# Turning the quantized activations one slot later in a GRU, attention, Runge-Kutta and FFN kernel

## The edit

TensorE issues the four transposes of `qx8` in slot 10 instead of slot 9: behind the matmuls of the stage in slot 10 and the mix behind them, and no longer between the mix of slot 9 and the last part of the down product (`down(i, 3)`), which stands in slot 9. TensorE has no other FFN work in slot 10. All other engines keep their order and their waits.

```diff
@@ -791,7 +791,7 @@
 
                 i = tile(0)
                 if i is not None:
-                    if k == 9:
+                    if k == 10:
                         pe.wait_ge(f_q8, i + 1)
                         for c in range(NC):
                             mm = pe.transpose(ps[:, 6, 0:2 * P].bitcast(BF16)[:, c * P:(c + 1) * P], qx8[:, c * P:(c + 1) * P], id_b)
```

## The program it belongs to

```python
def _derivative(q, p, drive, coupling, bias):
    i_couple = jnp.tanh(q) @ coupling.T
    dq = q - q ** 3 / 3.0 - p + drive + i_couple + bias
    dp = EPSILON * (q + ALPHA - BETA * p)
    return (dq, dp)
...
def _rk4_step(q, p, drive, coupling, bias):
    dq1, dp1 = _derivative(q, p, drive, coupling, bias)
    dq2, dp2 = _derivative(q + 0.5 * DT * dq1, p + 0.5 * DT * dp1, drive, coupling, bias)
    dq3, dp3 = _derivative(q + 0.5 * DT * dq2, p + 0.5 * DT * dp2, drive, coupling, bias)
    dq4, dp4 = _derivative(q + DT * dq3, p + DT * dp3, drive, coupling, bias)
...
qx, sx, sc = _reorder_quantize_x(xf, up_reorder_index)
g = _qlinear(qx, sx, sc, w_gate, up_reorder_index, out_idx=down_reorder_index)
u = _qlinear(qx, sx, sc, w_up, up_reorder_index, out_idx=down_reorder_index)
t = jax.nn.silu(g) * u
qt, st, sct = _reorder_quantize_x(t, down_reorder_index)
y = _qlinear(qt, st, sct, w_down, down_reorder_index)
```

## Baseline

| | before |
|---|---|
| median of the runs | 1658.5 us |
| the profiled execution | 1660.21 us, span 1658.4 us |
| granted TensorE clock, mean | 0.977 of full speed; 1.00 from 1200 to 1600 us |
| busy, share of the span | PE 90%, VectorE 66%, ScalarE 35%, GpSimd 23% |
| chain that ended last | PE 66%, VectorE 16%, issue 6%, ScalarE 6% |

### Profiler output for the unedited kernel

How to read it: one execution, slowest core, us unless ns; L and a number is a source line. 1 busy time by engine, 2 the same in 40 slices (tenths; PEclk the granted TensorE clock), 3 DMA queues, 4 the chain that set the end, 5 groups by cost and what they waited for, 6 DMA issues and landing times.

```text
span 1658.4 us, 46047 instructions
## 1 busy us (share of the span) xinstructions
PE 1497.7 (90%) x16582; PEld 930.0 (56%) x16623; DVE 1095.9 (66%) x3369; ACT 587.5 (35%) x1902; POOL 382.2 (23%) x554
## 2 busy tenths in 40 slices
PE   5999899996889999999999998788899999899984
PEld 1333333333765757676675754566666666666662
DVE  2898743333765747575755731578888888888885
ACT  2555443332021020202011020455555555555552
POOL 0222010000000000000000000245565555656554
PEclk9999999997999999999999998999999999999997
DMA  8332210003200000000000015001111111111111
GB/s 306 87 85 64 84 29 13 11 13 153 15 1 7 19 23 2 25 0 25 0 25 6 19 28 192 25 21 31 33 43 38 40 35 32 35 32 43 38 36 32
DMA packets 89105, 72.39 MB, mean 44 GB/s; under 512 B 30888, under 2 KB 81240, under 8 KB 88024
## 3 DMA queue, kind: packets, MB, share of 16 engines
q1 hardware_dynamic: 69976, 61.54, 12.4%
q0 software_dynamic: 1760, 5.77, 1.2%
q10 hardware_dynamic: 17312, 4.33, 1.1%
HBM read 54.65 MB, written 16.94 MB: 43 GB/s over the span
## 4 chain that ended last, share of the span: by engine, by line
PE 66%; DVE 16%; issue 6%; ACT 6%; DMA 2%; POOL 2%; SPq 1%; DVEq 0%; POOLq 0%; ACTq 0%
PE ps L667 13%; PE ps L657 13%; PE ps L762 11%; PE ps L601 9%; PE ps L593 5%; PE ps L701 3%; PE ps L725 3%; ACT mem L966 2%; PE ps L752 2%; DVE mem L1315 2%; DVE mem L1273 2%; ACT ps L958 2%; DMA mem<-in_xT 1%; PE ps L776 1%; PE ps L678 1%
## 5 line engine op out<-in xcount | busy, mean ns | idle before, releaser
L762 PE MATMUL ps<-mem 128*32 128x128 f32 x8192 | 280.2, 278 | 67.6 <-ACT mem L966 64.7
L762 PEld LDWEIGHTS ps<-mem 128*32 128x32 f32 x8192 | 212.5, 110 | 142.2 <-ACT mem L966 97.3
L657 PE MATMUL ps<-mem 128*128 128x512 f32 x512 | 224.6, 592 | 0.0
L667 PE MATMUL ps<-mem 128*128 128x256 f32 x1024 | 222.3, 379 | 0.0
L667 PEld LDWEIGHTS ps<-mem 128*128 128x128 f32 x1024 | 193.9, 190 | 26.0
L518 POOL TENSOR_TENSOR mem<-mem 128x128 f32<-128x128 f32 x64 | 30.8, 481 | 733.2 <-ACT mem L961 733.1
L593 PE MATMUL ps<-mem 128*32 128x384 f32 x2048 | 182.4, 498 | 8.0 <-DMA mem<-in_xT 8.0
L601 PE MATMUL ps<-mem 128*32 128x384 f32 x2048 | 178.2, 489 | 7.6 <-DVE mem L1123 3.4
L933 ACT ACTIVATE mem<-mem 128x512 f32<-128x512 f32 x32 | 19.7, 630 | 391.5 <-DVE mem L1213 391.5
L657 PEld LDWEIGHTS ps<-mem 128*128 128x128 f32 x512 | 95.6, 190 | 109.7 <-issue 109.3
L966 ACT ACTIVATE mem<-mem 128x64 f32<-128x64 f32 x512 | 102.9, 248 | 116.2 <-DVE mem L1273 116.2
(11 more groups left out here) (141 smaller groups left out, 2132.4 us busy)
## 6 DMA issues: line engine op xcount, KB each, us to landing
mem<-x_scr SPq DMA_DIRECT2D x128, 64.0 KB, 1.8
mem<-in_xT SPq DMA_DIRECT2D x64, 64.0 KB, 1.8
mem<-in_Wq SPq DMA_DIRECT2D x1, 4096.0 KB
mem<-in_Wo SPq DMA_DIRECT2D x1, 4096.0 KB, 22.5
mem<-in_x SPq DMA_DIRECT2D x16, 256.0 KB, 2.7
x_scr<-mem SPq DMA_DIRECT2D x32, 128.0 KB, 2.3
q_scr<-mem SPq DMA_DIRECT2D x64, 64.0 KB, 1.6
mem<-q_scr SPq DMA_DIRECT2D x64, 64.0 KB, 1.9
```

Source lines behind the costliest of these rows:

```text
L657: mm = pe.matmul(ps[:, 6 + pr, :], aoT[:, h, pr * P:pr * P + P], wo[:, h, :], start=(h == 0), stop=(h == HEADS - 1))
L667: mm = pe.matmul(ps[:, h % Q_BANKS, 0:BLK], wq[:, c, h * DH:(h + 1) * DH], xnb[:, c, :], start=(c == 0), stop=(c == NC - 1))
L762: mm = pe.matmul(ps[32 * j:32 * j + 32, st % 2, 0:P], thT[:, c, :], ct[:, c, j * P:(j + 1) * P], start=False, stop=(c == NC - 1), skip_gro ...
```

## Expected

The prediction took the single chain of Runge-Kutta stages to bound the kernel. It added 15 x 1.02 = 15.3 us, and some tenths for early groups, to the kernel before: 1674.0 us, range 1668.5 to 1678.0 us.

## Measured

Change in run time: +0.77%.

| | before | after |
|---|---|---|
| median of the runs | 1658.43 us (1656.18 to 1660.21, 4 runs) | 1669.74 us (1669.64 to 1674.33, 4 runs) |
| the profiled execution | 1660.21 us, span 1658.4 us | 1672.12 us, span 1670.2 us |
| ratio | | 1.0077, 95% interval 1.0063 to 1.0089 |
| one group in the steady part | 36.28 to 36.29 us | 37.26 to 37.28 us |
| granted clock, mean | 0.977 | 0.980 |

A forecast was written before the change was run, and what follows sets the result against it.

The forecast's parts named there:

- Removing the transposes from slot nine gains almost nothing: Slot nine, TensorE: 0.22 us of transposes leave, stage ten starts about 0.14 us earlier, but VectorE ends that stage.
- The wait and the copy, 1.02 us a group: Slot ten, ScalarE: copy awaits late transposes ahead of square and tanh; stage eleven's matmuls near 1309.88 instead of 1308.86 us.
- Behind it everything shifts alike: After stage eleven's delayed square: update, weights and the rest shift equally, so nothing of the 1.02 us is given back.
- The early groups lose some tenths more: Early groups, slot ten: without the 0.75 us L1388, stage eleven would be ready slightly earlier, so they lose some tenths more.
- The sum: Fifteen groups with integration stages: 15 x 1.02 = 15.3 us, plus some tenths in early groups; 1674.0 us predicted.
- The strongest way to the other side: Slot ten: copy does not hold the tanh; earlier last down product saves 0.28 us a group, 1654.3 us; chance faster 0.03.

The follow-up runs named there:

- those of the second: The unaltered changed kernel timed again against the kernel before, in more runs on one chip: 1671.52 us against 1655.71 us, ratio 1.0091.

## Afterwards

### Why the prediction was right

- **The main cause.** The kernel's last part runs in groups of 16 slots. In each slot every engine first does its part of one stage of the integrator (tanh on ScalarE, matmuls on TensorE, an update and a transpose on VectorE), and then a piece of FFN work. ScalarE runs its program in order, and its copy of the transposed activations stands in slot ten, ahead of the square and the tanh of stage eleven. With the transposes moved behind stage ten and its mix, the copy cannot start until 1313.01 us, although the state that the tanh needs was ready for the square at about 1312.43. The square starts at 1313.50, and the group is 37.27 us long instead of 36.29. That 0.98 us, in fifteen groups, is the slowdown. Moving ScalarE's copy behind that tanh as well, with TensorE's order as changed, gave it all back: groups of 36.21 us, and a time of 1654.4 us against 1655.96 of the kernel before in that comparison. The Trainium skill has the same picture of the queues in "PSUM — Partial Sum Buffer", section "Engine vs sequencer instructions": those of ScalarE, VectorE and GpSimd are strict first-in, first-out. The trace agrees: the square and the tanh stand behind a copy that is held until 1313.01 us, 0.58 us after the square could have started.

- **Removing the transposes from slot nine gains almost nothing: right, with a small misreading.** The prediction said that stage ten would start about 0.14 us earlier and end when it did, because VectorE is what ends it. The matmuls of stage ten start 0.27 us behind VectorE's instruction L1306 instead of 0.42 (1310.80 - 1310.53 against 1306.73 - 1306.31), so 0.15 us earlier, and from L1306 to the update of the state, L1315, it is 1.59 us instead of 1.63. Of the 0.15 us only 0.04 arrives. In the kernel before, TensorE and VectorE ended the stage nearly together. The chain in the profile goes over VectorE, but TensorE was later by these 0.04 us: the update starts 1.21 us behind the first matmul of stage ten (1307.94 - 1306.73), as in stage eleven, where the trace says that it waited for the matmuls (1310.08 - 1308.86 = 1.22). In the changed kernel it is 1.32 us (1312.12 - 1310.80), and the update starts 0.67 us behind VectorE's FFN instruction L1388 instead of 0.71. In the steady groups that is 0.67 in all five traces with the transposes in slot ten, and 0.71 in both with them in slot nine.

- **The wait and the copy, 1.02 us a group: right, and nearly in size.** The prediction put the copy 0.95 us behind the start of the update, the square 1.43 and the matmuls 1.94. Measured were 0.89, 1.38 and 1.88. The sum in the group is -0.04 us (slot ten), +0.96 (from the update to the matmuls of stage eleven, 1.88 instead of 0.92), and +0.07 from the update of stage eleven to the matmuls of the next stage (1.11 us instead of 1.04), 0.99 where the group lost 0.98. Runs priced the wait and the copy each. Cutting the copy from 512 to 128 columns shortened the group by 0.32 us, the copy's own 0.60 - 0.28. Letting the transposes end 0.76 us sooner, ahead of the mix, shortened it by 0.76 us. For an ACTIVATE with immediate scale and bias the Trainium skill ("ScalarE: Activation LUTs", section "What ACT_TABLE_LOAD costs") states 186 ns + 0.833 ns for each column; an estimate from it for 384 columns less is 0.32 us, and the trace agrees with 0.32 us. The whole copy would take 0.61 us by it, and took 0.60.

- **Behind it everything shifts alike: missed by 0.07 us.** The prediction put nothing for what follows stage eleven. Stage twelve needs a seed, which VectorE's L1292 writes and which waits for a sum of GpSimd's (L522, then L528). These rows are of the kernel before, and then of the one after:

```profile
1308.79 0.95 DVE L1406 TENSOR_TENSOR mem<-mem 128x768 f32<-128x768 f32 x1
...
1309.31 0.74 POOL L522 TENSOR_TENSOR mem<-mem 128x128 f32<-128x128 f32 x1 [1.79 <-ACT mem L961]
...
1310.27 0.29 POOL L528 TENSOR_SCALAR mem<-mem 128x128 f32<-128x128 f32 x1 [0.22 <-POOL mem L522]
...
1310.72 0.27 DVE L1292 TENSOR_TENSOR ps<-ps,mem 128x128 f32<-128x128 f32 x1
```

```profile
1314.02 0.95 DVE L1406 TENSOR_TENSOR mem<-mem 128x768 f32<-128x768 f32 x1
1314.45 0.83 POOL L522 TENSOR_TENSOR mem<-mem 128x128 f32<-128x128 f32 x1 [2.72 <-ACT mem L961]
...
1315.50 0.29 POOL L528 TENSOR_SCALAR mem<-mem 128x128 f32<-128x128 f32 x1 [0.22 <-POOL mem L522]
...
1315.90 0.30 DVE L1292 TENSOR_TENSOR ps<-ps,mem 128x128 f32<-128x128 f32 x1
```

In slot twelve the seed starts 0.68 us behind the update of stage eleven instead of 0.64 (1315.90 - 1315.22 and 1310.72 - 1310.08) and takes 0.30 us instead of 0.27. GpSimd's sum ends 0.57 us behind the start of that update instead of 0.48. It is the sum that moved the seed: in the four traces in which ScalarE's copy stands ahead of the late square (the changed kernel twice, the copy cut short, the transposes ahead of the mix) the seed starts 0.10 us behind the end of L528 in the steady groups. In the other three it starts 0.15 us behind it, and 0.30 us behind the start of VectorE's transpose. Behind that stands the square once more. VectorE's L1406 comes behind the square and so starts (with 0.95 us of FFN work) 0.02 us after the matmuls of stage eleven, where it started 0.07 us ahead of them, and L522 ends 0.31 us behind the end of L1406 in all seven traces. Why it keeps that distance no run shows.

- **The early groups lose some tenths more: mostly missed.** The prediction had them lose more because they lack VectorE's L1388 in slot ten. The first group with a transposed tile lost 0.98 us, like the others, and the second 1.15.

- **The sum.** Fifteen groups give 599.33 - 584.45 = 14.9 us between the first and the last stage matmul, where 15.3 us and some tenths were predicted. The medians of the first comparison differ by 11.3 us (by the ratio it is 12.8, interval 10.4 to 14.8), those of the second by 15.8 (by the ratio 12.6 to 17.4). The gap of 4.3 us between the predicted 1674.0 and the measured 1669.74 us is thus for the most part not in the groups. The forecast was added to the 1658.5 us of three runs, and the kernel before had medians of 1655.7 and 1656.0 us in the later comparisons. Its times go with the mean granted clock: of 25 runs, the three at 0.978 average 1658.7 us, the ten at 0.980 average 1655.9. Its first profiled run, with 1660.21 us, had 0.977. At the same clock the two kernels differ by about what the groups give: at 0.979 1672.0 us (four runs) against 1657.2 (four), at 0.981 1669.9 (five) against 1655.5 (six). These pairs come from different comparisons.

- **The strongest way to the other side fell.** It had the copy not holding the tanh and each group keeping 0.28 us, for 1654.3 us. The copy does hold the tanh. The last down product does come earlier, by 0.22 us against the mix ahead of it (1310.41 - 1309.64 = 0.77 instead of 1306.42 - 1305.43 = 0.99), and the kernel with transposes and copy both moved shows what earlier work on TensorE and the later copy are worth together: 36.29 - 36.21 = 0.08 us a group, of which 0.03 came with the copy moved alone, and in 10 runs a gain of 0.12% (interval 0.03% to 0.22%).

What stays open is the scatter outside the groups. The seven traces, with the same work ahead of it, start the integrator between 1022.7 and 1025.8 us, and the trace of the kernel before is the latest of them. Between 400 and 600 us the granted clock is 0.94 in the two latest (1025.3 and 1025.8 us), 0.95 in the next two (1024.0 and 1024.2) and 0.96 in the three earliest (1022.7 to 1023.5); 1.0 is 2.4 GHz. Behind the last stage matmul the span lasts 48.1 and 47.5 us in the two traces with the transposes in slot nine, and 46.3 to 47.0 us in the five with them in slot ten. The mean granted clock over that stretch does not order them: 0.76 and 0.77 in the first two, 0.74 to 0.79 in the five. Whether the order of the drain has a part in this was not tried.

### What to carry to other kernels

Where every engine runs its own program in order, a piece of work that is moved on the producer moves the wait of its consumer with it, and what stands behind the consumer waits too, even if its own input is ready. So before a piece is moved, look at what the consuming engine does next: here that was the tanh that the whole chain turns on. Move the pair, producer and consumer, or let the consumer come behind its critical work. Price such a move by the end of the producer's new slot against the moment at which the critical input is ready, plus the time for which the consumer then holds its engine (0.58 + 0.49 us for the square here), not by the length of the piece that was moved (0.22 us here, for a loss of 0.98).

### What the runs showed of the hardware

The same 128 x 512 copy took 0.60 us in the trace when ScalarE had to wait for its input, and 0.57 us when it followed on a running instruction. The instruction behind the copy of 0.60 us started 0.49 us after its start, so about 0.1 us of it is overlapped.

Four 128 x 128 bf16 transposes, 0.22 us of the chain, cost nothing where TensorE had waited before: in the kernel before it waited 0.19 us ahead of stage eleven. With transposes and copy both moved the trace has no such wait, yet stage eleven came 0.90 us behind the update instead of 0.92. The room for them is an estimate: those 0.19 us and the 0.15 us by which the matmuls of stage ten start earlier.

GpSimd's sum of 128 x 128 (L522) took 0.74 us when it started 0.52 us behind the start of VectorE's 128 x 768 sum (L1406), and 0.83 us when it started 0.43 us behind it. In all seven traces it ended 0.31 us after VectorE's.
